# Attention score rows stored for 4 KB pieces and fetched in quarters, four mask steps apart

### What is the reference?

```python
feats = (X @ W).reshape(-1, H, D)
a_self = jnp.einsum('nhd,hd->nh', feats, att_self)
a_neigh = jnp.einsum('nhd,hd->nh', feats, att_neigh)
scores = a_self.T[:, :, None] + a_neigh.T[:, None, :]
scores = jax.nn.leaky_relu(scores, negative_slope=0.2)
scores = scores + (-10000000000.0 * (1.0 - A))[None, :, :]
attn = jax.nn.softmax(scores, axis=-1)
out = jnp.einsum('hij,jhd->ihd', attn, feats)
...
x = _layernorm(x + _L1_gnn_ref(x, adj, ...), axis=-1)
```

### What does the change do?

The scratch tensor is ordered by group of eight tiles, then head, then tile, where it was ordered by tile and then head. The 1024 scores of one head in one group are then 4 KB in one piece of memory; before, each piece was one tile's 512 bytes. The store of a group writes the same scores in the new order. From the second pair on, a head's row of 2 MB (with the broadcast) is fetched in four transfers of 512 KB; the first is issued when the buffer is free, and each of the four also waits for a count of finished masks that lies four steps after that of the one ahead. The first row of head 0 was four transfers already and still is; the first row of head 1 is still one transfer. The counts on which the readers wait follow.

```diff
+ROW_GAP = 4
...
         def row_of(pr, e):
-            return 16 * pr + (64 if e == 0 else 16)
+            return 16 * GROUPS * pr + (16 * GROUPS if e == 0 else 16)
...
-            s_of_head = sc_rows.rearrange("(t h) c -> h t c", h=H)
-            row_of_tiles = [row.rearrange("p (t c) -> p t c", c=P) for row in s_row]
+            s_of_tile = sc_rows.rearrange("(b h t) c -> b t h c", b=GROUPS, h=H)
+            s_of_head = sc_rows.rearrange("(b h t) c -> h b (t c)", b=GROUPS, h=H)
+            row_of_groups = [row.rearrange("p (b n) -> p b n", b=GROUPS) for row in s_row]
 
             def store_s(b):
                 sp.wait_ge(srow_copied, b + 1)
-                sp.dma_start(sc_rows[8 * H * b:8 * H * (b + 1), :], s_rows[:, b, :]).then_inc(srow_stored, 16)
+                sp.dma_start(s_of_tile[b], s_rows[:, b, :]).then_inc(srow_stored, 16)
 
             def load_s(b):
-                sp.dma_start(row_of_tiles[0][:, 8 * b:8 * b + 8, :], s_of_head[0:1, 8 * b:8 * b + 8, :].to_broadcast([P, 8, P]))\
+                sp.dma_start(row_of_groups[0][:, b:b + 1, :], s_of_head[0:1, b:b + 1, :].to_broadcast([P, 1, 8 * P]))\
                     .then_inc(row_loaded[0], 16)
...
-            sp.dma_start(row_of_tiles[1], s_of_head[1:2, :, :].to_broadcast([P, T, P])).then_inc(row_loaded[1], 16)
+            sp.dma_start(row_of_groups[1], s_of_head[1:2, :, :].to_broadcast([P, GROUPS, 8 * P])).then_inc(row_loaded[1], 16)
             for pr in range(1, PAIRS):
                 for e in range(2):
                     sp.wait_ge(row_free[e], 2 * pr)
-                    sp.dma_start(row_of_tiles[e], s_of_head[bass.ds(2 * pr + e, 1), :, :].to_broadcast([P, T, P])).then_inc(row_loaded[e], 16)
+                    for b in range(GROUPS):
+                        sp.wait_ge(mask_ready, STEPS * (pr - 1) + T * (e + 1) + ROW_GAP * b)
+                        sp.dma_start(row_of_groups[e][:, b:b + 1, :], s_of_head[2 * pr + e:2 * pr + e + 1, b:b + 1, :].to_broadcast([P, 1, 8 * P]))\
+                            .then_inc(row_loaded[e], 16)
```

### What did one profiled run look like?

One profiled execution on the slowest core, in us unless ns is written; L12 is line 12 of the kernel. 1 busy time (PEld: TensorE's weight loads), 2 busy tenths in 40 slices (PEclk: granted clock), 3 DMA queues, 4 the chain that ended last, 5 costly groups with the idle time before them and its releaser, 6 DMA issues.

```text
span 1222.5 us, 41651 instructions
## 1 busy us (share of the span) xinstructions
PE 895.4 (73%) x19640; PEld 867.6 (71%) x19640; DVE 834.0 (68%) x1197; ACT 575.1 (47%) x314; POOL 158.7 (13%) x323
## 2 busy tenths in 40 slices
PE   4677775157387474874838747774899999999998
PEld 3677674156387473874738747774699999999998
DVE  5899987458388684887838888887544354344755
ACT  4777773457388383784837848874500000000000
POOL 1344440300000800008000070000000000000000
PEclk8888886578688686887867878877899999999999
DMA  8999972330401204014040030100000000000000
GB/s 291 396 414 412 418 320 47 83 49 3 70 3 25 49 3 64 10 19 55 4 61 12 19 55 3 42 3 2 1 2 2 2 2 2 1 2 2 10 14 14
DMA packets 53275, 91.20 MB, mean 75 GB/s; under 512 B 11248, under 2 KB 44272, under 8 KB 44784
## 3 DMA queue, kind: packets, MB, share of 16 engines
q1 hardware_dynamic: 52208, 88.35, 24.0%
q10 hardware_dynamic: 896, 0.20, 0.1%
HBM read 86.31 MB, written 2.23 MB: 72 GB/s over the span
## 4 chain that ended last, share of the span: by engine, by line
PE 44%; DVE 19%; ACT 15%; issue 13%; DMA 8%; ACTq 0%; POOL 0%; SPq 0%; DVEq 0%; POOLq 0%
PE bank L685 28%; ACT big L509 10%; PE bank L661 10%; DMA big<-in_adj_dram 7%; DVE big L918 6%; DVE big L774 6%; PE bank L668 4%; ACT mask L509 4%; DVE big L911 3%; DVE mask L911 2%; DVE rg L886 1%; DMA scratch_rows<-big 1%; PE bank L581 1%; PE bank L639 1%; PE bank L718 0%
## 5 line engine op out<-in xcount | busy, mean ns | idle before, releaser
L685 PEld LDWEIGHTS bank<-big,adj 128*128 128x128 fp8e4 x4096 | 337.9, 98 | 0.4 <-issue 0.2
L685 PE MATMUL bank<-big,adj 128*128 128x192 bf16 x4096 | 338.1, 246 | 0.0
L661 PE MATMUL bank<-aux,big 128*128 128x54 bf16 x5632 | 198.9, 194 | 179.6 <-issue 90.8
L509 ACT ACTIVATE big<-big,line 128x4096 fp8e4<-128x4096 f32 x68 | 256.1, 3794 | 156.8 <-PE bank L661 141.9
L661 PEld LDWEIGHTS bank<-aux,big 128*128 128x128 fp8e4 x5632 | 180.0, 102 | 187.8 <-issue 123.8
L911 DVE SCALAR_TENSOR_TENSOR big<-big,shifts,adj 128x1024 int32<-128x1024 int32 x136 | 182.7, 1360 | 60.1 <-ACT big L509 59.6
L668 PE MATMUL bank<-aux,adj 128*128 128x54 bf16 x4096 | 173.3, 198 | 14.2 <-issue 14.2
L509 ACT ACTIVATE mask<-big,line 128x4096 fp8e4<-128x4096 f32 x40 | 151.8, 3794 | 51.1 <-PE bank L661 50.9
L458 ACT ACTIVATE root<-stat,epsc 128x8 f32<-128x8 f32 (+2 forms) x21 | 6.3, 300 | 335.0 <-DVE stat L1040 257.1
L668 PEld LDWEIGHTS bank<-aux,adj 128*128 128x128 fp8e4 x4096 | 148.0, 103 | 14.6 <-issue 14.5
L615 PE MATMUL bank<-aux,big 128*128 128x64 bf16 x3072 | 117.3, 208 | 52.4 <-POOL aux L388 52.1
(11 more groups left out here) (155 smaller groups left out, 517.4 us busy)
## 6 DMA issues: line engine op xcount, KB each, us to landing
big<-in_adj_dram SPq DMA_DIRECT2D x64, 1024.0 KB, 7.5
big<-scratch_rows SPq DMA_DIRECT2D x7, 2048.0 KB, 28.1
big<-scratch_rows SPq DMA_DIRECT2D x4, 512.0 KB, 10.4
feat<-in_x_dram SPq DMA_DIRECT2D x2, 512.0 KB, 5.7
scratch_x<-big SPq DMA_DIRECT2D x4, 256.0 KB, 7.2
big<-scratch_x SPq DMA_DIRECT2D x1, 1024.0 KB, 4.9
out_dram<-feat SPq DMA_DIRECT2D x7, 128.0 KB, 2.0
scratch_rows<-big SPq DMA_DIRECT2D x4, 32.0 KB, 4.6
```

The source lines that it names most:

```text
L509: nc.scalar.activation(mask[k % RING].bitcast(FP8), s_row[e], ACT.Prelu, bias=line[:, 1, 2 * pr + e, k % T // 2:k % T // 2 + 1], scale=lin ...
L661: last = nc.tensor.matmul(bank[SUM_BANKS[e][it // PER_BANK]][:, c0:c0 + C3], m8[:, it * P:(it + 1) * P], g[:, jt, e, :, :].rearrange("p q ...
L685: last = nc.tensor.matmul(bank[SP_BANKS[it % ring]][:, 0:3 * F], adj8[:, jt, it * P:(it + 1) * P].bitcast(FP8), parts_of[:, w, jt, :, :].r ...
```

### How fast was the old version?

| | before |
|---|---|
| median of 3 runs | 1225.28 us (1223.61 to 1225.92) |
| profiled execution | 1224.29 us, span 1222.5 us |
| busy: TensorE matmul, weight load | 895.4 us (73%), 867.6 us (71%) |
| busy: VectorE, ScalarE, GpSimd | 834.0 us (68%), 575.1 us (47%), 158.7 us (13%) |
| chain of waits, by engine | PE 44%, DVE 19%, ACT 15%, issue 13%, DMA 8% |
| attention stage | about 240 to 780 us of the span |

### Faster or slower?

New time over old: 0.9371, so faster.

The changed kernel takes 1148.03 us (median of 4 runs, 1145.09 to 1148.88), against 1224.44 us for the kernel before (4 runs, 1223.57 to 1225.92). The ratio is 0.9371, with a 95% interval of 0.9350 to 0.9391: 76.4 us faster. The profiled execution took 1147.89 us, with a span of 1146.1 us.

The account below looks back on a forecast made before the run. The prediction saw the attention stage bound by a ScalarE, VectorE and TensorE loop, none busy throughout, with TensorE stopped 105 us. From a saving between 62 and 105 it took 77: 1225 - 77 = 1148 us, range 1120 to 1185.

Parts of the forecast that it names:

- the gain in the attention stage: Attention stage, 240 to 780 us: saving taken as 77 us, between 62 and 105.
- The stops are instruction fetch: Attention stage: TensorE's 105 us of stops read as its DMA-fetched instructions standing behind thousands of 512-byte pieces.
- the instructions on hand: TensorE during a quarter's fetch: instructions already on hand should bridge the estimated 3 to 5 us landing.
- a floor of 62: Attention stage: VectorE's 400.09 us of work at 84% busy takes 478 us, a saving of 62.
- a ceiling of 105: Attention stage: at best all ten TensorE waits vanish, 540 - 105 = 435 us.
- What was said to cost nothing: Row's last quarter in the attention stage: issued twelve mask steps into a head, read twenty steps later, no cost.
- the strongest other way: Attention stage: each of 24 quarters stops TensorE, costing 134 us against 105 removed, near 1254 us; slower given 0.05.

### Why the prediction came out right, and which of its terms was in the wrong place

The time was forecast at 1148 us and measured at 1148.03. The exactness is luck: the gain in the attention stage was put 16 us too high (77 for 61.1), and a gain of 15 us ahead of it was left out.

**The main cause.** The kernel before fetched the score rows in 512-byte pieces, 4096 to a row of 2 MB. A row took 28.1 us to land, during which the DMA engines brought TensorE's instructions too late, and TensorE stopped for 105 us in ten waits of the attention stage. In 4 KB pieces a whole row lands in 8.5 us, a quarter in 3.6, and the stops are gone (0.2 us left). The larger pieces alone, with each row still in one transfer, gave 1151.97 us, 74.5 us less than the kernel before beside it, where the whole change gave 76.4; the four transfers alone, in the old pieces, gave 1193.93 us, 32.5 us less.

**The stops are instruction fetch.** This was read from the profile: TensorE stands in the middle of a group of matmuls that read one mask, and the releaser is only given as "issue". The trace of the kernel before bears it out twice. In each of the seven long stops exactly one block of 16 KB came in on the queue of the instructions, and TensorE went on 1.4 us after the block had landed (in the stop from 315.28 to 331.13 us the block came in from 326.71 to 329.68 us). And the stops stand a whole number of blocks apart. Two of the six stretches from the start of one stop to the start of the next (length; busy us and instructions of PE, PEld, DVE, ACT, POOL; TensorE clock; DMA share; GB/s):

```profile
252.82:315.28 62.46, 41.00 (x1280) 40.05 (x1280) 42.17 (x38) 40.25 (x11) 0.00 (x0) 0.76 0.14 25
...
552.05:623.09 71.04, 45.83 (x1408) 44.52 (x1408) 59.56 (x45) 45.37 (x13) 28.09 (x19) 0.78 0.22 29
```

They hold 2560 and 2816 matmuls and weight loads, ten and eleven times 256. The other four, counted by the starts of the instructions, hold 2816 once and 3327 three times, and in each of these three the trace has one semaphore instruction of TensorE besides: 3328 is thirteen times 256. The whole run has 39 280 matmuls and weight loads and 153 blocks on this queue, 257 to a block. So from stop to stop TensorE ran a whole number of blocks of its own instructions, and these blocks are what the queue carried.

The runs agree. With a copy of 2 MB in 512-byte pieces from memory to memory, which no instruction reads or waits for until the end of the kernel, behind each of six rows of the changed kernel, the stops came back, up to 20.3 us long and again, counted in the same way, a multiple of 256 instructions apart, and the kernel took 1258.93 us. The same copy in 4 KB pieces left it at 1166.94 us.

The Trainium skill, Runtime: NRT & Kernel Launch, "Instruction fetch mechanics", says that each engine's instructions are refilled by DMA in blocks of 16 KiB, 256 instructions, and that the cost of crossing a block is mostly hidden. The blocks agree with the trace (153 packets, 2.51 MB); hidden the fetch was only as long as no long transfer ran beside it. The Trainium skill, DMA: Bandwidth & Descriptors, "Queues, rings and completion order", says that a DMA engine goes round between its queues packet by packet, 64 descriptors at most. If a fetch needed one such turn it would not stand behind a whole row; in the stop from 315.28 us on 1785 pieces, about 112 to an engine, passed before the block came, so here one turn was not enough. What in the DMA engines makes the fetch wait so long stays open.

**What a transfer may take before it hurts.** The prediction said that a quarter would land in 3 to 5 us and that the instructions on hand would bridge that. A quarter landed in 3.6 us, and no stop followed. In the kernel before TensorE went on for 7.3 to 16.9 us after the issue of a row. Two of the seven stretches from an issue to the stop, in the same columns:

```profile
307.53:315.28 7.75, 6.59 (x174) 6.51 (x175) 5.94 (x6) 5.35 (x2) 0.00 (x0) 0.63 0.38 76
...
235.92:252.82 16.90, 8.88 (x238) 8.58 (x239) 12.45 (x9) 14.39 (x4) 3.33 (x2) 0.70 0.50 78
```

TensorE ran 349 instructions (matmuls and weight loads) in the short one and 477 in the long one, and in all seven 347 to 477, though the times differ by more than two: what runs out is instructions, not time. Transfers that landed in 3.6, 9.8, 13.6, 28.1 and 35.0 us (quarters, whole rows and copies in 4 KB pieces, then rows and copies in 512-byte pieces) cost stops of 0.0, 0.8, 3.9, 15.0 and 21.1 us each, the waits divided by the number of transfers. Above some 10 us most of each further microsecond of a transfer is stop. Quarters in 512-byte pieces don't fit this row: they landed in 8.7 us and cost 2.0 us each. They followed each other closely, but no run tells whether that is why.

**How much comes back: the step that was mis-sized.** The prediction put the whole 77 us into the attention stage, between a floor of 62 (VectorE's work at the share at which it was busy outside the stops, 84%) and a ceiling of 105, without a reason for the place between them. The stage gave 61.1 us, the floor. The floor came out by two shifts that nearly cancel: VectorE's work in the stage grew from 392.74 to 413.55 us, and its busy share came to 87%. What the removed stops were worth differs from place to place. The stage has four pairs of two halves, 32 mask steps each, and seven halves can be compared.

The three halves that end a pair, in which GpSimd does nothing, gained 19.2, 17.1 and 18.8 us, which is more than the stops in them (46.8 us by the chain of waits against 55.1 us). TensorE's granted clock in these halves rose from 0.75-0.79 to 0.85-0.88, which is the likely rest: after a stop of 15.85 us it stood at 0.50 of full speed (1.2 of 2.4 GHz) from 331 to 340 us, where 32 matmuls on a mask took 1.62 us against 0.96 us at full clock.

The three that begin a later pair gained 1.2, -1.7 and 5.5 us, although each had a stop of 13.7 to 16.1 us. There, before, VectorE was busy for 12.2 to 12.9 us of the stop and GpSimd for 12.8 to 15.8, so GpSimd slowed VectorE while TensorE stood anyway (VectorE's mask instruction took 1634 ns on average from 388 to 425 us). Without the stop the slowing falls where TensorE waits for masks: the instruction takes 1911 ns there, where it takes 1279 without GpSimd. (The Trainium skill, GPSIMD Engine Reference, "Specifications", says that the two engines share their interfaces to the on-chip memory, with contention for VectorE's instructions that have two inputs there. This instruction reads the result of a comparison and the adjacency, and the trace agrees.) With GpSimd's work left out in both kernels these three halves gain 26.9 us where they gain 5.0 with it. The rest of what the stops had there is not paid even then; that VectorE's own work in the stops is the reason was argued and not tried.

Nor was the first half tried, which gained 1.1 us for a stop of 10.5: its GpSimd work stayed in all kernels. In this half GpSimd was busy for 3.33 us before and 20.98 after, and VectorE for 48.68 and 65.31. Part of what the kernel before did while ScalarE waited for the first row now falls into the half, which by this reading takes back much of what its stop had cost.

**The term that was missing.** The first row of head 0 was already fetched in four transfers, and the prediction looked only at the stage behind it. But these too were in 512-byte pieces, 10.4 us to landing in the median, the last store of the score rows took 9.2 us to land beside them, and ScalarE stood for 14.91 us until the row was in. In 4 KB pieces the first comparison starts at 220.57 us, not at 235.32: 14.8 us. The idle time of 14.91 us ahead of that comparison stood in the trace of the kernel before.

**What was said to cost nothing, and the strongest other way.** The prediction held that the later arrival of a row's last quarter costs nothing. It cost nothing: in the stage of the kernel after, TensorE, ScalarE and VectorE are released by each other and by GpSimd, never by a row's DMA. The other way, that each of the 24 quarters stops TensorE by itself for about 5.6 us, ending near 1254 us, is in part what happens to quarters in 512-byte pieces (2.0 us each, 47.5 us in all); quarters that land in 3.6 us do not do it.

### What carries over to other kernels?

An engine that stands in the middle of a straight run of instructions, released by "issue", while a transfer of many small pieces is under way, may be short of instructions: see whether a block on the instruction queue lands just before the engine goes on, count the pieces and the time to landing of the transfer, and make the pieces larger before spreading the transfer out. A stop is worth its length only where nothing else was done in it; a stage is best cut into its repeating halves and each compared, since here three of them paid all and four paid little. The fetch at the entry of a stage belongs into the sum as well as those inside it.

### What did the runs show of the hardware?

A broadcast row of 2 MB moved at about 80 GB/s in 512-byte pieces with the DMA engines 0.62 busy, and landed 3.3 times sooner in 4 KB pieces (8.5 against 28.1 us; 9.8 us where all rows were single transfers in 4 KB pieces). In a stop of the kernel before, 16 us of this traffic let one block of 16 KB of instructions through, although the engines were busy for only 61.9% of the time by their packets. And TensorE came to its stop 347 to 477 matmuls and weight loads after the issue of a row, and at most 477 after the last block ahead of the stop had landed. The Trainium skill, Runtime: NRT & Kernel Launch, "Instruction fetch mechanics", puts what TensorE holds at 2048 instructions; these seven stops came far sooner, and the measurement decides.
